# Statistics ahead of set-up in cross attention, and another order of the opening of the expert part

**Profile.** How to read it: one execution, slowest core, us unless ns; L and a number is a source line. 1 busy time by engine, 2 the same in 40 slices (tenths; PEclk the granted TensorE clock), 3 DMA queues, 4 the chain that set the end, 5 groups by cost and what they waited for, 6 DMA issues and landing times. The chain is left out here.

```text
span 1713.7 us, 73725 instructions
## 1 busy us (share of the span) xinstructions
PE 1581.5 (92%) x27840; PEld 1263.9 (74%) x27840; DVE 1354.7 (79%) x2918; ACT 1227.7 (72%) x2753; POOL 841.5 (49%) x1742
## 2 busy tenths in 40 slices
PE   6999999997999999999999999999999966899997
PEld 5888888885777777777777777777777744778886
DVE  5899999994788888888888888888888874656554
ACT  3666666663888888888888888888888862567664
POOL 4566666662455555555555555555555544111101
PEclk8899999996999999999999999999999986899999
DMA  5540000000001111011111011110111124121221
GB/s 148 161 134 0 0 0 0 0 0 19 20 27 39 37 37 37 25 37 37 37 37 30 31 37 37 37 37 25 37 37 42 31 68 150 42 91 61 85 82 63
DMA packets 71421, 79.46 MB, mean 46 GB/s; under 512 B 8033, under 2 KB 61602, under 8 KB 71330
## 3 DMA queue, kind: packets, MB, share of 16 engines
q1 hardware_dynamic: 69794, 74.05, 14.1%
q0 software_dynamic: 1536, 4.10, 0.7%
HBM read 42.34 MB, written 35.92 MB: 46 GB/s over the span
## 5 line engine op out<-in xcount | busy, mean ns | idle before, releaser
L1061 DVE TENSOR_REDUCE a_nmax<-a_psM 128x8 bf16<-128x1024 f32 x256 | 312.0, 1219 | 106.9 <-PE a_psM L1211 105.5
L875 POOL TENSOR_TENSOR a_parts<-a_parts 128x512 f32<-128x512 f32 x128 | 162.3, 1268 | 240.6 <-ACT a_parts L987 240.6
L977 ACT ACTIVATE a_pT<-a_psE 128x1024 f32<-128x1024 f32 x256 | 252.4, 1061 | 4.9 <-PE a_psE L1238 4.9
L987 ACT ACTIVATE a_parts<-a_psO,a_half_rows 128x256 f32<-128x256 f32 x512 | 202.7, 494 | 71.7 <-DVE a_oT L1077 70.1
L1068 DVE RECIPROCAL a_rden<-a_parts 128x256 f32<-128x256 f32 x128 | 223.6, 1747 | 14.2 <-POOL a_parts L875 10.7
L1260 PE MATMUL a_psA<-a_w_o,a_oT 128*128 128x256 f32 x512 | 146.5, 409 | 29.2 <-DVE x_rows L1083 27.8
L341 DVE TENSOR_TENSOR g_X<-g_X,g_fac 128x256 f32<-128x256 f32 (+1 forms) x384 | 153.9, 401 | 0.8
L1230 PE MATMUL a_psE<-lent_q,a_kT 32*128 32x256 f32 x2048 | 146.6, 400 | 4.7 <-issue 1.9
L1250 PE MATMUL a_psO<-a_pT,a_v 128*32 128x128 f32 x4096 | 138.9, 276 | 8.0 <-ACT a_pT L977 6.1
L1260 PEld LDWEIGHTS a_psA<-a_w_o,a_oT 128*128 128x128 f32 x512 | 88.0, 191 | 65.7 <-issue 48.5
L1196 PE MATMUL a_psE<-lent_w,a_cT 128*128 128x256 f32 x512 | 130.1, 398 | 1.7
(11 more groups left out here) (227 smaller groups left out, 3692.3 us busy)
## 6 DMA issues: line engine op xcount, KB each, us to landing
x_rows<-in_x SPq DMA_DIRECT2D x64, 256.0 KB, 2.8
a_cT<-in_ctx_turned SPq DMA_DIRECT2D x64, 256.0 KB, 2.7
out_x<-x_rows SPq DMA_DIRECT2D x16, 1024.0 KB, 4.7
x_early<-x_rows SPq DMA_DIRECT2D x48, 260.0 KB, 2.9
x_late<-x_rows SPq DMA_DIRECT2D x16, 260.0 KB, 3.3
f_w<-in_L_ffn_w SPq DMA_DIRECT2D x2, 1024.0 KB, 11.2
f_work<-scratch_idx SPq DMA_DIRECT2D x1, 512.0 KB, 6.1
lent_w<-in_L_xattn_Wq SPq DMA_DIRECT2D x1, 256.0 KB
```

Of the source, the lines that this page charges most:

```text
L875: eng.tensor_tensor(parts[:, 0], parts[:, 0], parts[:, 1], ALU.add).then_inc(joined, 1)
L977: eng.activation(pT[:, r, 2 * pair:2 * pair + 2], psE[:, 2 * pair:2 * pair + 2].rearrange("p q (k t) -> p q k t", k=4), ACT.Exp).then_inc( ...
L987: last = eng.activation(parts[:, odd, what], psO[:, odd * 2 * P:(odd + 1) * 2 * P], ACT.Copy, scale=half_rows[:, half:half + 1])
L1061: eng.tensor_reduce(out, psM[:].rearrange("p q (k s) -> p q k s", k=4), AX.X, ALU.max, negate=True).then_inc(nmax_done, 1)
```

**Old kernel.**

| what | value |
|---|---|
| median of 3 runs | 1717.68 us (1716.59 to 1722.8) |
| the profiled execution's own time, and its span | 1715.58 us, 1713.7 us |
| busy share of the span: PE, DVE, ACT, POOL | 92%, 79%, 72%, 49% |
| first instruction of cross attention on VectorE | 401.75 us |
| PE busy and its granted clock (share of full speed) in 395 to 410 us | 11.86 us of 15, 0.50 |
| the same in 1426 to 1436 us | 7.21 us of 10, 0.83 |
| the same in 1436 to 1446 us | 6.40 us of 10, 0.66 |

**Reference program.**

```python
x = x + gla(layernorm(x))                       # gated linear attention, K = V = 64
x = x + cross_attention(layernorm(x), ctx)      # 16 heads of 16, keys and values from ctx
x = x + ffn(layernorm(x))                       # mixture of depths, below
# ffn(x): per row, weights = x @ router_w + router_b; the best 15 of 128 positions are selected
#   hn = rmsnorm(x_sel); q, k = rope(heads(hn @ wq)), rope(heads(hn @ wk)); v = heads(hn @ wv)
#   a = softmax(q k' / 4 + attention_mask[sel][:, sel]);  x1 = x_sel + (a v) @ wo
#   x2 = x1 + gelu(rmsnorm(x1) @ w1) @ w2; out[sel] = x2 * w_sel; out += x * (1 - sel_mask)
```

**Change tried.** In cross attention VectorE runs `stats_of(0)` and `mean_of(0)` before the set-up, and the other engines' waits for the set-up move from the start of the phase to its first users in unit 0. ScalarE asks for the table set of the exponential at its start. In the drain `dot_of` comes after the second `residual`. In the expert part tile 1's rows are centred in turn -2, tile 0's keys are copied in turn -1 ahead of selections 0 and 1, and on TensorE `mask_rows(0)` and `mask_rows(1)` come after the turning of tile 0's keys and queries; ScalarE's mask copies move from the end of turn -2 to turn -1, behind `queries(0)`.

```diff
@@ xattn_phase, gpsimd
-            eng.wait_ge(w_dma, NW)
-            eng.wait_ge(setup_v, 2)
-
             def rstd_of(u):
+                if isinstance(u, int) and u == 0:
+                    eng.wait_ge(w_dma, NW)
...
             def bias_out(u):
+                if isinstance(u, int) and u == 0:
+                    eng.wait_ge(w_dma, NW)
+                    eng.wait_ge(setup_v, 2)
@@ xattn_phase, scalar
+            eng.preload_act_table_set("exp_and_others")
             eng.wait_ge(w_dma, NW)
-            eng.wait_ge(setup_v, 1)
...
             def queries(u, parity):
+                if isinstance(u, int) and u == 0:
+                    eng.wait_ge(setup_v, 1)
@@ xattn_phase, vector
             eng.wait_ge(w_dma, NW)
...
+            stats_of(0)
+            mean_of(0)
             for odd in range(2):
                 eng.tensor_scalar(qb_cols[:, odd, :], b_cols[:, 0, :], odd_scale[:, odd:odd + 1], None, ALU.mult)
...
             def body(i, parity, on):
-                if on(1):
+                first = isinstance(i, int) and i == -1
+                if on(1) and not first:
                     stats_of(i + 1)
...
-                if on(1):
+                if on(1) and not first:
                     mean_of(i + 1)
-                if on(-3):
+                if on(-3) and on(0):
                     dot_of(i - 3)
...
                 if on(-2):
                     residual(i - 2, 1)
+                if on(-3) and not on(0):
+                    dot_of(i - 3)
@@ tail_phase, scalar
                 if on(1):
                     queries(i + 1)
+                    if i == -1:
+                        mask_copy(0)
+                        mask_copy(1)
+                        mask_copy(2)
+                        for w in range(2):
+                            eng.wait_ge(choice.late_dma[w], choice.late_count)
...
-                if i == -2:
-                    for w in range(2):
-                        eng.wait_ge(choice.late_dma[w], choice.late_count)
-                    mask_copy(0)
-                    mask_copy(1)
-                    mask_copy(2)
@@ tail_phase, vector
-                if on(2):
+                if on(2) and i != -1:
                     centred(i + 2)
                 if i == -2:
                     choice.angles(eng, c, 0, FIRST, first, ang, turns_of, over)
+                    centred(1)
                     scale_tables(0, 0, FIRST)
-                    select(0)
-                    select(1)
...
                 if i == -1:
+                    keys(0)
+                    select(0)
+                    select(1)
                     masks(0)
                     select(2)
...
-                if on(1):
+                if on(1) and i != -1:
                     keys(i + 1)
@@ tail_phase, tensor
-                if i == -1:
-                    mask_rows(0)
-                    mask_rows(1)
                 if on(1):
                     turn_keys(i + 1)
...
                 if on(1):
                     turn_queries(i + 1)
                 if i == -1:
+                    mask_rows(0)
+                    mask_rows(1)
                     mask_columns(0)
```

More of the change, by code:

```diff
@@ L1110, in dot_of @@
                 eng.tensor_reduce(ln3_dot[:, bass.ds(u * 2, 2)], prod[:], AX.X, ALU.add).then_inc(dot_done, 1)
+            stats_of(0)
+            mean_of(0)
+            for odd in range(2):
+                eng.tensor_scalar(qb_cols[:, odd, :], b_cols[:, 0, :], odd_scale[:, odd:odd + 1], None, ALU.mult)
+            eng.tensor_copy(ident_bf[:], ident[:])
+            eng.tensor_copy(x_rows[:, :, POS], pos_i[:])
+            eng.tensor_copy(head_row[:], head_sel[:])
+            eng.memset(nmax[:], 0.0)
+            eng.memset(v1[:], 1.0).then_inc(setup_v, 1)
+            eng.wait_ge(bias_ps, 1)
+            eng.tensor_tensor(b_o[:], psO[:, 0:D], b_o[:], ALU.add).then_inc(setup_v, 1)
+            eng.wait_ge(setup_v, 2)
             def body(i, parity, on):
-                if on(1):
+                first = isinstance(i, int) and i == -1
+                if on(1) and not first:
                     stats_of(i + 1)
```

**Predicted.** Both fills were taken as bound by TensorE waiting for a short chain, the long loop untouched; 0.5 + 0.9 (cross attention) + 1.7 (expert lead) + 0.2 (drain) = 3.3 us, so 1714.4 us, range 1710.5 to 1718.5 us.

**Effect.** The kernel needs nearly the same time, 0.45% less.

| | before | changed | ratio (95% interval) |
|---|---|---|---|
| median, 17 runs each | 1716.76 us | 1708.14 us (1701.82 to 1717.74) | 0.9955 (0.9942 to 0.9967) |
| a second comparison, 20 and 12 runs | 1716.55 us | 1708.53 us | 0.9956 (0.994 to 0.9973) |
| span of the profiled execution | 1713.7 us | 1705.8 us | |
| PE busy, DVE busy | 1581.5, 1354.7 us | 1577.3, 1357.0 us | |

First the stretch that answers to the earlier trace rows, the opening of cross attention, in the timeline of the changed kernel (its first phase ended earlier, so times are read from the bias products, which began at 401.74 us before and at 397.72 here).

A forecast was written before the change was run, and what follows sets the result against it.

The forecast's parts named there:

- term for the expert part's opening: Expert part's lead: mask products start near 1425.5 us, about 0.8 us of transposes leaves their chain; about 1.7 us gained.
- the index transfers bind the rest: Expert part's lead: index transfers still limit what remains after earlier mask products and removed transposes; about 1.7 us gained.
- The forecast for cross attention's opening: Cross attention's start: about 0.5 us from keys starting when the context lands, about 0.9 us from the earlier table load.
- loading ScalarE's table ahead of time: Cross attention's opening: the 1.28 us table load, moved into idle time before the first exponential, gives 0 to 1.28, about 0.9 us.
- VectorE's statistics, moved ahead by 3.3 us: Cross attention's opening: statistics come some 3.3 us earlier, but TensorE's key products limit the gain to about 0.5 us.
- the later reduction in the drain: Drain: the later place of one reduction gives perhaps 0.2 us.
- The strongest way to slower: Expert part: two more issue gaps, each followed by a 3.7 us projection instead of 1.9; 8.4 us back, 1722.8 us; slower 0.02.
- within 0.5%: Whole kernel: time stays within 0.5% of before, chance 0.94; faster by over 0.5% 0.04, slower 0.02.
- the range: Whole kernel's time: 1710.5 to 1718.5 us, around a forecast of 1714.4 us.
- the mis-sized term: Expert part's opening: the forecast gain of about 1.7 us from the shifted lead.

**Why the prediction was wrong.**

The main cause that the runs show lies in the expert part's opening, and there in one step: centring tile 1's rows on VectorE ahead of the first two one-hot selections, which wait for indices from HBM. With that step tile 0's scores came 16.05, 16.26 and 16.33 us after the first row centred, in three traces; with the old order they came after 19.50, 20.06 and 21.05. That is 4.0 of the measured 8 us. In timed runs the step alone, in a kernel otherwise as before, ran at 0.9958 (0.9941 to 0.9976) of the time before; the whole change beside it at 0.9956. The change of cross attention's opening alone ran at 0.9993 and 1.0003. But the whole new order of the expert part's opening alone, which holds the step, ran at only 0.9986 and 0.9976, so the timed runs say less surely than the traces what the step is worth. The rest of the 8 us goes, by the estimate below, with a higher granted clock of TensorE, and the cause of that stays open.

The step of the prediction that failed is its term for the expert part's opening: 1.7 us, where 4.06 us were measured (from the first row centred to tile 0's scores 15.44 us instead of 19.50). It said that TensorE's products with the attention mask would start about 1.4 us earlier, that the turning of tile 0's keys and queries would leave their chain, and that the index transfers bind the rest (1.4 and 0.8 us, of which it took 1.7). The start came as said: 8.61 us after the first row instead of 10.03. The transfers did bind: the second selection began 8.80 us after that row, and 8.81 before. The whole gain lies behind it. From the second selection to the scores there were 10.69 us before and 6.64 with the change, and the forecast had no term for what grew shorter there.

With the one step alone those 10.69 us became 7.23, and two things make up the 3.46. First, before, the mask products of both selections stood on TensorE behind tile 1's transposes, and the second large one ended 5.20 us after the second selection began; with the step those of the first selection were done before the second was ready, and it ended after 1.73. TensorE now waited 0.80 us for tile 0's rotated keys, so that 2.6 us were left of it at the second step of the mask's multiplication. Second, the third selection took 0.48 us instead of 1.30, some 0.8 us.

The products themselves also grew shorter. TensorE had idled 4.10 us before them, and the two large ones took 1.68 and 1.92 us in 6 us whose mean granted clock was 0.74, between the levels of 1.2 and 2.4 GHz (0.50 and 1.00); behind the earlier rows they took 1.02 each at 1.00, some 1.6 us less in the whole change. The forecast had no term for that. The Trainium skill, "TensorE: Matmul & The Clock Gate", Part 1, says that the lower clock is the default state and that activity releases it; the traces agree, with the same products at 1.89 and 1.91 us behind 3.37 us of idle time in a kernel with the new opening of cross attention alone, and at 1.03 and 1.10 us behind gaps under 0.7 us with the one step.

The forecast also missed that the third selection would run before GpSimd's long scaling of weights: in the whole change 0.69 us instead of 1.30, some 0.6 us. In every trace it took 0.47 to 0.69 us ahead of that scaling and 1.11 to 1.67 us inside it. The Trainium skill, "GPSIMD Engine Reference", section Specifications, says that GpSimd's SBUF interfaces are shared with VectorE and that some VectorE instructions contend there; the traces agree in effect, and no run here shows the interface itself.

The forecast for cross attention's opening was 0.5 us from key products that no longer wait for VectorE's set-up, and 0.9 us from loading ScalarE's table ahead of time. The first was there: the keys started 2.76 instead of 3.25 us behind the bias products, TensorE's first work of that phase, and the query products 0.8 us earlier. The second was mis-sized: the scores that the first exponential reads were written only 0.33 us before the exponential began, so about 0.3 us could be gained of the load's 1.28. And neither is seen at the end. From the bias products to the first row of the expert part the kernels with the new opening took 1012.1 to 1014.0 us, those with the old one 1012.6 to 1015.2; the means differ by 0.7 us, less than the spread within either group. Two sayings of the forecast held: VectorE's statistics, moved ahead by 3.3 us, would not bring 3.3 us, and the later reduction in the drain would bring 0.2. In three traces of each order the time from the start of the last but one routing product to the last store was 4.68 to 4.69 us instead of 4.91 to 4.92.

The strongest way to slower was that two more idle gaps of TensorE would fall in the expert part, each with a slow projection behind it. It did not come: behind tile 0's scores five projections took over 2.5 us in the trace before, and five in that of the whole change. From tile 0's scores to the end the traces spread from 273.9 to 283.6 us, in no order of kernels.

That the time would stay within 0.5% held, but the range failed, and the mis-sized term alone would not have broken it. The forecast started from 1717.68 us, the median of three runs, and seventeen gave 1716.76. With 4.75 us for the expert part's opening (to the scores 15.45 us over the five traces with its whole new order, 20.20 over the three with the old), nothing for cross attention and 0.2 for the drain that makes about 1711.8 us, inside the range; 1708.14 is 3.7 us lower. The forecast put the drift of the granted clock at nothing, and left 4 us either way. Runs of the kernel before alone lie between 1712.0 and 1722.8 us. In the eleven traces the first phase, with the same code in all, ended at 396.3 to 399.3 us where its granted clock in 30 to 60 us was 0.89 to 1.00, and at 399.7 to 403.3 us where it was 0.72 to 0.83. Of the 7.9 us between the two traced runs 4.0 fell in that phase: that part of the pair is luck.

What goes with the clock can be estimated from the timed runs. Among runs of the kernel before, the span was 0.7 to 1.0 us shorter for each 0.001 of mean granted clock (20, 23 and 29 runs on three chips). The table takes 0.9 us; each figure left is uncertain by some 2 us.

| kernel, against the kernel before on its chip | mean span shorter by | granted clock higher by | left at equal clock |
|---|---|---|---|
| whole change | 7.9 us | 0.0048 | 3.6 us |
| earlier rows of tile 1 alone | 7.1 us | 0.0027 | 4.7 us |
| the same with cross attention's new opening | 4.5 us | 0.0026 | 2.1 us |
| expert part's opening alone, twice | 3.2 and 4.2 us | 0.0012 and 0.0017 | 2.2 and 2.6 us |
| cross attention's opening alone, twice | 1.3 and -0.1 us | 0.0013 and 0.0010 | 0.2 and -1.0 us |

At equal clock every kernel with the earlier rows is 2 to 5 us faster, and cross attention's opening alone is not. Of the whole change's 7.9 us some 4.3 go with its higher clock. Some 1.6 us of them may be the mask products, which the change itself brought to the higher clock. Whether an earlier start of the expert part also raises the clock in the tiles behind it, or the runs drew it in code that is the same, is not shown.

**What to carry to other kernels.**

Look in a fill for the instruction of another stream that stands in the queue ahead of, or behind, the one that waits for data: moving one ready 0.4 us instruction ahead of a wait for a transfer gave 4.0 of the 4.75 us by which the whole new order shortened the expert part's opening. A transfer that binds the start of a chain says nothing of the work queued behind it: here all of the gain lay there. When idle time ahead of matmuls goes, cost the matmuls behind it at both levels of the granted clock: here they went from 1.68 and 1.92 us to 1.02 each. And before trusting a difference of a few us in one pair of traces, compare a stretch whose code is the same in both: here that stretch alone differed by 4.0 us. With many timed runs, compare kernels at equal granted clock too.

**What the runs showed of the hardware that was not expected.**

The same code drew very different clocks: 0.72 and 0.94 in 30 to 60 us of two kernels with the same first phase. Eight identical query products took 1.99 us in some traces and 3.4 to 3.8 in others, and in two traces of one kernel 1.99 and 3.78. They took 1.99 us even where TensorE had idled 2.35 us ahead of the key products, and 3.38 where it had idled 1.21. The Trainium skill, "TensorE: Matmul & The Clock Gate", Part 1, says that the count of matmuls at the lower clock varies from run to run of one kernel; the traces agree.

A table load on ScalarE took 1.28 us and no more: the exponential behind it began at 429.47 us, 0.01 us after the load's end and 1.31 us after the end of the copy in front of it (428.16 us). Most of that was hidden, as the exponential's input was ready only at 429.14 us.
